# Mask added by TensorE to both sets of scores, a new order of two int8 attentions, and a repacked projection, in a four-block transformer kernel

## Chip, cores and metric

The kernel runs on one core of one Trainium2 chip. The metric is the device time of one execution in microseconds. A core has TensorE (PE in the rows, its weight loads PEld), VectorE (DVE), ScalarE (ACT), GpSimd (POOL) and SyncE (SP), which only issues transfers here. Each engine works through its own list of instructions in order; semaphores alone tie the lists together.

## What is computed

x has 64 tiles (B = 64) of 128 tokens by 288 channels, 16 heads of 18. Four blocks follow one another; the change touches parts of the first and the last:

```python
# block L0, int8: a row-wise quantised self attention, then a masked cross attention
h = layer_norm(x, ln1);  q8, s, sm = quant_act(h)
a = attn(q, k, v);       x = x + quant_linear(quant_act(a), wo1)
h = layer_norm(x, ln2);  q = quant_linear(quant_act(h), wq2)
logits = q @ k / sqrt(18) + mask          # mask: one 128x128 matrix per tile, the same for all heads
p = softmax(logits);     x = x + quant_linear(quant_act(p @ v), wo2)
# block L3: fake quantisation needs the least and largest element of all q, k and v first
n1 = _ln(h);  q, k, v = n1 @ Wq1, n1 @ Wk1, n1 @ Wv1     # second time: k, v = ctx @ Wk2, ctx @ Wv2
```

All of it is float32, except that the quantised rows and the int8 weights travel as bfloat16 integers.

## The kernel before

The program is a row of stages, each one an `nc.Block` in which every engine runs its own loop over the 64 tiles: weight rounding, `contexts8` (keys and values of the cross attention), `int8("self8")`, `int8("cross8")`, `feed8`, `contexts`, `vip` twice, then `project`, `row_sums` and `attention("round")` twice, and `feed3`. Stages don't overlap.

**`int8`** (line 1222 on) is software-pipelined by hand. `sweep6` calls `body(i, ...)` of each engine for i from -4 to 64, and one body touches several tiles: it starts the layer norm of tile i+4 (flag N4), rounds the rows of tile i+3 (N), projects tile i+2 (F), makes the scores of tile k = i+1 (S), exponentiates tile i (A) and finishes tile j = i-1 (T_). Per tile the heads go through this:

- VectorE takes mean and variance (`norm_vector_a`), GpSimd the inverse root (`norm_pool_a`), VectorE centres and scales (`norm_vector_b`, line 346), GpSimd applies gain and shift (`norm_pool_b`, lines 351 and 353), VectorE finds the row's largest magnitude and scales (`round_vector`, lines 364 to 370), ScalarE rounds (`round_scalar`, line 377), GpSimd adds six columns for the zero points (`round_pool`).
- TensorE turns the rows (line 423), projects them (line 1501) into bank 4 (and 5), VectorE scales the result (`tmp`, line 1379), GpSimd adds the bias into `hd` (line 1334).
- TensorE turns the heads (line 1463) and makes the scores with queries on the partitions, banks 0 to 3 (line 1512). VectorE takes the row maximum (line 1391), negated, into a spare column of each head of `hd`. These heads with their maximum are turned again (top turn, line 1463) and copied by ScalarE (`mT`, line 1452), and a second product makes the scores with keys on the partitions, the maximum already subtracted, in the same banks 0 to 3 (line 1487). ScalarE's one exponential of 128x2048 makes `P` from them (line 1427).
- TensorE multiplies with the values into bank 6 (line 1532), ScalarE copies that (`oT`), TensorE turns it back, VectorE divides and rounds, TensorE turns (line 423) and projects (line 1541), VectorE adds the residual (`y`, lines 1399 and 1401), GpSimd adds the bias into x (line 1347).

In `cross8` the mask comes in both orientations, `mask[:, w, 0]` and `mask[:, w, 1]`, multiplied by sqrt(18) on GpSimd (line 1324). For the maximum it is added by VectorE into an SBUF tile `ms` of 128x2048 (line 1386), from which the maximum is taken. For the second product it is added by TensorE: a matmul with the identity and the mask broadcast over four heads starts each of the four banks (`all_masks`, line 1469), and the product accumulates onto it. Two banks are done behind the values, two behind the top turn:

```python
if S and not own:
    pe.wait_ge(*added.after(k))
    all_masks(w, 0, 2)
```

Banks 0 to 3 thus pass from scores to masks to transposed scores to the exponential and to the next scores.

**`project`** (line 1728 on) makes q, k and v of each tile and scans them for their extremes. Body i of TensorE turns the rows of tile i+2 (line 423) and then multiplies tile i+1 (line 1847): the contraction of 288 is cut in chunks of 128, 128 and 32 rows, the 864 output columns in two banks of 432 (with `cross` in 288, 144 and 432). ScalarE copies the 864 columns to `nat` (line 1818), VectorE takes the largest and least of it (lines 1798, 1799) and only then centres tile i+3 (line 346), GpSimd applies gain and shift (lines 351, 353), and the rows are ready to be turned.

## Time and profile before

| | us |
|---|---|
| median of 3 runs (8240.69 to 8246.87) | 8245.11 |
| the profiled execution, its own time | 8249.38 |
| its span, first to last instruction | 8247.6 |
| busy in the span: PE / DVE / ACT / POOL | 6470.4 / 4192.3 / 3546.1 / 2274.6 |
| `int8("self8")`, first to last exponential | 427.1 to 1186.5 |
| `int8("cross8")`, first to last exponential | 1239.2 to 2130.9 |
| `project`, first and second, first to last `nat` copy | 4675.8 to 5019.2, 5949.3 to 6316.9 |

The windows of rows 1 below are `self8`, `cross8` (both from first to last exponential) and 200 us of the rounded attention. A group row of the trace gives line, engine and operation, output and inputs, shapes and count, and durations; a timeline row gives start, duration, engine, line, operation, and in brackets how long the engine was idle before and what ended that. A float32 matmul shows as two records. Rows that follow each other on one line are merged into one with a count; the end of a matmul is modelled, so the distance to the next start is the better price.

### The profile page before, as it was taken

Reading aid. Unit: us, or ns where it says so; the run is one execution under the profiler, and the core shown is the slowest. Engines: PE = TensorE matmul, PEld = TensorE weight load, DVE = VectorE, ACT = ScalarE, POOL = GpSimd, SP = SyncE. Lnnn points to the kernel's source line nnn. Section 1 sums busy time; section 2 is a strip of 40 time slices with the busy share of each in tenths; the row PEclk is TensorE's granted clock in tenths of the full one; section 3 lists DMA queues with packets and bytes.
Section 4 is the critical chain, followed back from the end, with each engine's and each line's share of the span. In section 5 each row is a group of like instructions: output and inputs, shape, how many; then the busy total and the mean of one; then the engine's idle time right before and its main releaser. Section 6 shows DMA issues by size and latency. Waiting matters only on the chain. (4 is left out here: it accounts for less than half of the span.)

```text
span 8247.6 us, 174508 instructions
## 1 busy us (share of the span) xinstructions
PE 6470.4 (78%) x58488; PEld 4015.2 (49%) x58488; DVE 4192.3 (51%) x7952; ACT 3546.1 (43%) x8906; POOL 2274.6 (28%) x3324
## 2 busy tenths in 40 slices
PE   3688878888788799999999994227797226779999
PEld 2455545555333466777777542114453113445445
DVE  4166656666688412433343355767644776711111
ACT  0155544444455213444444325986423996611111
POOL 0055544444355200000000144541134551111110
PEclk9778778888655699999999996559998558989999
DMA  4400001111000252111111122322232332200000
GB/s 136 133 1 0 0 9 40 37 39 37 21 0 0 80 193 88 37 36 40 37 37 36 50 82 95 111 93 71 68 109 104 109 113 62 66 28 9 11 9 12
DMA packets 353752, 461.48 MB, mean 56 GB/s; under 512 B 119680, under 2 KB 229312, under 8 KB 353376
## 3 DMA queue, kind: packets, MB, share of 16 engines
q1 hardware_dynamic: 353632, 459.90, 17.9%
q8 instruction: 73, 1.20, 0.1%
q14 instruction: 47, 0.39, 0.0%
HBM read 264.71 MB, written 195.05 MB: 56 GB/s over the span
## 5 line engine op out<-in xcount | busy, mean ns | idle before, releaser
L1998 ACT ACTIVATE junk<-ps,bias,const 128x128 bf16<-128x128 f32 x2048 | 959.4, 1367 | 6.2 <-DVE bias L1952 6.2
L1998 ACT ACTIVATION_READ_ACCUMULATOR junk<-ps,bias,const 128x1 f32 x2048 | 939.4, 1114 | 0.0
L2027 PE MATMUL ps<-kT,qT 32*128 32x128 bf16 x2048 | 155.5, 302 | 675.5 <-ACT qT L2011 440.0
L1934 POOL TENSOR_SCALAR nat<-nat,const 128x288 f32<-128x288 f32 x384 | 545.9, 1431 | 407.1 <-DMA nat<-qkv_dram 391.2
L2262 PE MATMUL ps<-actT,wu 128*128 128x512 f32 x1152 | 515.8, 599 | 3.4 <-ACT actT L2244 3.4
L2027 PEld LDWEIGHTS ps<-kT,qT 32*128 32x128 bf16 x2048 | 88.3, 126 | 742.7 <-ACT junk L1998 702.2
L1847 PE MATMUL ps<-wqkv,actT 128*128 128x432 f32 (+3 forms) x1152 | 446.8, 512 | 0.0
L1949 DVE TENSOR_REDUCE negm<-ps 128x8 f32<-128x1024 f32 x256 | 313.4, 1224 | 255.0 <-PE ps L2027 254.9
L2235 ACT ACTIVATE gel<-ps,bu 128x512 f32<-128x512 f32 x144 | 91.9, 684 | 808.1 <-PE ps L2269 808.1
L2548 POOL COPY row<-x 128x288 f32 (+1 forms) x128 | 54.6, 427 | 1295.5 <-PE ps L2660 1295.2
L2601 ACT ACTIVATE P<-ps 128x2048 f32<-128x2048 f32 x128 | 240.3, 1877 | 352.3 <-PE ps L2644 352.3
L2582 DVE TENSOR_REDUCE hq<-ps 128x16 f32<-128x960 f32 (+1 forms) x256 | 301.7, 1221 | 155.3 <-PE ps L2678 155.3
L351 POOL TENSOR_TENSOR row<-row,gain 128x288 f32<-128x288 f32 x320 | 253.2, 791 | 405.7 <-DVE row L346 405.7
L2723 PE MATMUL ps<-wo,oaT 128*128 128x288 f32 (+1 forms) x1280 | 360.2, 419 | 1.7 <-ACT oaT L2613 1.7
L2262 PEld LDWEIGHTS ps<-actT,wu 128*128 128x128 f32 x1152 | 214.2, 190 | 292.2 <-issue 286.7
L1818 ACT COPY nat<-ps 128x864 f32<-128x864 f32 x128 | 112.5, 879 | 564.6 <-PE ps L1847 564.6
L2294 PE MATMUL ps<-wd,hT 128*128 128x288 f32 x1152 | 310.5, 435 | 54.3 <-ACT actT L2244 45.9
L2203 DVE SCALAR_TENSOR_TENSOR hT<-ps,bu,gel 128x512 f32<-128x512 f32 x144 | 102.2, 747 | 475.5 <-ACT gel L2235 475.5
L423 PE MATMUL ps<-identb,na_int 128*128 128x128 bf16 (+1 forms) x576 | 105.0, 268 | 296.6 <-DVE tmp L1379 151.2
L969 PE MATMUL ps<-wo,oaT 128*128 128x288 f32 (+1 forms) x768 | 254.5, 453 | 83.8 <-ACT oaT L430 83.8
L2588 DVE TENSOR_TENSOR x<-ps,x 128x288 f32 (+1 forms) x128 | 58.6, 458 | 509.9 <-PE ps L2723 509.9
L1798 DVE TENSOR_REDUCE most<-nat 128x864 f32 (+1 forms) x128 | 134.8, 1053 | 348.8 <-ACT nat L1818 348.8
(280 smaller groups left out, 16090.3 us busy)
## 6 DMA issues: line engine op xcount, KB each, us to landing
qkv_dram<-nat SPq DMA_DIRECT2D x128, 432.0 KB, 2.4
nat<-qkv_dram SPq DMA_DIRECT2D x128, 432.0 KB, 3.3
v_dram<-vs SPq DMA_DIRECT2D x96, 512.0 KB, 3.0
q_dram<-hd SPq DMA_DIRECT2D x128, 384.0 KB, 2.4
hd<-q_dram SPq DMA_DIRECT2D x128, 256.0 KB, 2.6
kt_dram<-ks SPq DMA_DIRECT2D x96, 256.0 KB, 2.2
hv<-v_dram SPq DMA_DIRECT2D x128, 136.0 KB
hd<-v_dram SPq DMA_DIRECT2D x64, 256.0 KB, 2.7
```

Of the source, the lines that this page charges most:

```text
L351: g.tensor_tensor(s.row[:, u, :], s.row[:, u, :], s.gain[:], ALU.mult).then_inc(scaled.up(), 1)
L969: last = mm(ps[:, OUT, 0:C], oaT[0:kk, c, :], w8[0:kk, c, wc:wc + C] if quant else wo[0:kk, c, :], start=c == 0, stop=c == KC - 1, skip_gr ...
L1847: last = pe.matmul(ps[:, 4 + 2 * w + bank, x0 - lo_:x1 - lo_], src[0:kk, w, c, :], wq[0:kk, c, x0:x1], start=c == 0, stop=c == 2, skip_gro ...
L1934: last = g.tensor_scalar(r, r, const[:, 3 + m:4 + m], const[:, 8 + m:9 + m], ALU.mult, ALU.max)
L1949: v.tensor_reduce(negm[:, u, 8 * h:8 * h + 8].rearrange("p (b c) -> p b c", c=4), sc, X, ALU.max, negate=True).then_inc(maxed.up(), 1)
L1998: last = act.activation(junk[:, n, :], ps[:, 2 * h + b_, 128 * c:128 * c + 128], ACT.Exp, bias=bias[:, u, n:n + 1], scale=const[:, 6:7], a ...
L2027: last = pe.matmul(ps[:, j, 128 * c:128 * c + 128], qT[r, u, c, :], kT[r, u, c, :], start=True, stop=True, skip_group_check=True)
L2262: pe.matmul(ps[:, 2 + 2 * (f % 3) + half, :], wu[:, c, half * FF + 128 * f:half * FF + 128 * f + 128], actT[:, u, c, :], start=c == 0, sto ...
L2294: last = pe.matmul(ps[:, q % 2, 0:C], hT[:, u, f, 128 * q:128 * q + 128], wd[:, f, :], start=f == 0, stop=f == NF - 1, skip_group_check=True)
L2582: last = v.tensor_reduce(by_slot(hq[:, w, :, D + m:D + m + 1])[:, :, :, 0], ps[:, 0:4, :].rearrange("p j (c k) -> p j c k", c=4)[:, :, :, ...
L2601: act.activation(P[:].rearrange("p b q -> p (b q)"), ps[:, 0:4, :].rearrange("p b q -> p (b q)"), ACT.Exp, scale=1.0 / ROOT).then_inc(expe ...
L2723: last = mm(ps[:, 4, 0:C], oaT[0:kk, c, :], wo[0:kk, c, :], start=c == 0, stop=c == 4, skip_group_check=True)
```

## The change

1. `cross8`: VectorE's addition, the tile `ms` and the semaphore `added` go. TensorE lays the mask of the first orientation into all four banks ahead of the first product too, and the mask of the second orientation into all four banks behind the top turn.
2. `cross8`: the output half of a tile moves one iteration back (j = i-2 in place of i-1), with the product with the values of tile i-1 now between projection and scores; `sweep7` runs one iteration more. `P` has two buffers, in both kinds.
3. Both kinds: the statistics of the next layer norm move to the head of VectorE's and GpSimd's body, its second half ahead of the residual; the output projection moves behind the top turn on TensorE. In `self8` the tile lags and the place of the value product stay.
4. `project`: three groups of 288 columns, one for each of q, k, v, in banks of their own; the 32-row remainders of the three lie on partitions 0, 32 and 64, are held in a tile `wt`, and are multiplied last, one behind the other. ScalarE copies the remainder of the turned rows to three places (once for `cross`, where the host lays out the context so).

```diff
-        def sweep6(eng, body):
+        def sweep7(eng, body):
-                return [0 <= i + d < B for d in (4, 3, 2, 1, 0, -1)]
+                return [0 <= i + d < B for d in (4, 3, 2, 1, 0, -1, -2)]
...
-            for i in range(B - 4, B + 1):
+            for i in range(B - 4, B + 2):
...
-                P = sb(st, "P", [128, 16, 128])
+                P = sb(st, "P", [128, 2, 16, 128])
...
-                    ms = sb(st, "ms", [128, 16, 128])
...
   # GpSimd
+                            j, jw, O_ = (i - 1, w, T_) if own else (i - 2, u, U_)
+                            if own:
+                                rstd_of()
+                                rows_of()
+                                output_of()
+                            else:
+                                if S:
+                                    g.wait_ge(*mask_in.after(i + 1))
+                                    hold(g)
+                                    g.tensor_scalar(mask[:, w], mask[:, w], ROOT, None, ALU.mult).then_inc(mask_up.up(), 1)
+                                output_of()
+                                rstd_of()
+                                rows_of()
...
-                            if T_:
+                            if N4:
+                                norm_pool_b(g, i + 4, u, s)
+                            if O_:
                                 g.wait_ge(*y_res.after(j))
                                 g.tensor_tensor(xb(j), y[:], bo[:], ALU.add).then_inc(x_new.up(), 1)
-                            if N4:
-                                norm_pool_b(g, i + 4, u, s)
...
   # VectorE
+                            def rows_of():
+                                if N4:
+                                    norm_vector_a(v, i + 4, u, s)
+                                if N:
+                                    round_vector(v, i + 3, w, s.row[:, w, :], a, normed, n_amax, n_s, n_rs, n_round, n_int)
+                            if own:
+                                rows_of()
+                            if O_:
...
+                            if not own:
+                                rows_of()
...
-                                if not own:
-                                    v.wait_ge(*mask_up.after(k))
-                                    v.tensor_tensor(ms[:], ps[:, 0:4, :].rearrange("p b (c k) -> p (b c) k", c=4),
-                                                    mask[:, w, 0:1, :].broadcast_to((128, 16, 128)), ALU.add).then_inc(added.up(), 1)
-                                    v.wait_ge(*added.after(k))
-                                    src = ms[:].rearrange("p (j c) k -> p j c k", c=4)
...
                             if N4:
-                                norm_vector_a(v, i + 4, u, s)
-                            if T_:
+                                norm_vector_b(v, i + 4, u, s)
+                            if O_:
                                 v.wait_ge(*out_proj.after(j))
...
   # ScalarE
-                                if later(i, 1):
-                                    act.wait_ge(*valued.after(j))
-                                act.activation(P[:].rearrange("p b q -> p (b q)"), ...
+                                if later(i, 2):
+                                    act.wait_ge(*valued.after(i - 2))
+                                act.activation(P[:, u].rearrange("p b q -> p (b q)"), ...
...
   # TensorE
-                            if T_:
-                                pe.wait_ge(*o_up.after(j))
-                                head_turns(6, oT[:].rearrange("p c q -> p (c q)")).then_inc(o_turned.up(), 1)
+                            if T_ and own:
+                                turn_output(i - 1)
...
+                            if T_ and not own:
+                                values(i - 1, w)
                             if S:
                                 pe.wait_ge(*q_cols.after(k))
                                 pe.wait_ge(*(k_cols if own else k8_in).after(k))
                                 if A:
                                     pe.wait_ge(*exped.after(i))
+                                if not own:
+                                    pe.wait_ge(*mask_up.after(k))
+                                    all_masks(w, 0, 0, 4)
...
+                            if T_ and not own:
+                                turn_output(i - 1)
                             if N:
...
-                            if A:
+                            if A and own:
+                                values(i, u)
+                            if S:
+                                pe.wait_ge(*maxed_all.after(k))
+                                head_turns(TOP, hd[:, w, 0:H, :].rearrange("p h d -> p (h d)")).then_inc(top_turned.up(), 1)
                             if S and not own:
-                                pe.wait_ge(*added.after(k))
-                                all_masks(w, 0, 2)
-                            if T_:
+                                all_masks(w, 1, 0, 4)
+                            if O_:
                                 pe.wait_ge(*oa_up.after(j))
                                 ...
                                 last.then_inc(out_proj.up(), 1)
-                            if S:
-                                pe.wait_ge(*maxed_all.after(k))
-                                head_turns(TOP, ...).then_inc(top_turned.up(), 1)
-                            if S and not own:
-                                all_masks(w, 2, 4)
...
   # project
-                wq = sb(st, "wqkv", [128, NC, 3 * C])
+                wq = sb(st, "wqkv", [128, 2, 3 * C])
+                wt = sb(st, "wt", [96, C])
...
-                                turned_copy(act, actT[:, u], u, False, act_up)
+                                tail = ps[0:LAST, u, 256:384]
+                                for m in range(1 if cross else 3):
+                                    act.copy(actT[32 * m:32 * m + LAST, u, 2, :], tail)
+                                act.copy(actT[:, u, 0:2, :], ps[:, u, 0:256].rearrange("p (c q) -> p c q", c=2)).then_inc(act_up.up(), 1)
...
-                                for bank, lo_, hi_ in ((0, 0, 432), (1, 432, 864)):
-                                    spans = [(lo_, hi_)] if not cross or bank else [(0, C), (C, 432)]
-                                    for x0, x1 in spans:
-                                        src = ctxT if cross and x0 >= C else actT
-                                        for c, kk in chunks(C):
-                                            last = pe.matmul(...)
+                                for m in range(3):
+                                    src = ctxT if cross and m else actT
+                                    for c in range(2):
+                                        pe.matmul(ps[:, 2 + 3 * w + m, 0:C], src[:, w, c, :], wq[:, c, C * m:C * m + C],
+                                                  start=c == 0, stop=False, skip_group_check=True)
+                                for m in range(3):
+                                    r = slice(32 * m, 32 * m + LAST)
+                                    last = pe.matmul(ps[:, 2 + 3 * w + m, 0:C], (ctxT if cross and m else actT)[r, w, 2, :], wt[r, :],
+                                                     start=False, stop=True, skip_group_check=True)
```

## Rows read from the trace of the kernel before

**Rows 1.** Windows: length, busy PE, PEld, DVE, ACT, POOL, then PEclk, DMA share, GB/s.

```profile
427.10:1186.50 759.40, 625.00 (x7972) 419.04 (x7972) 511.88 (x1107) 395.30 (x806) 389.00 (x735) 0.80 0.00 0
1239.20:2130.90 891.70, 761.80 (x8042) 456.93 (x8042) 602.04 (x1105) 363.05 (x743) 351.10 (x672) 0.86 0.13 38
...
5600.00:5800.00 200.00, 157.44 (x1908) 98.62 (x1908) 150.06 (x288) 127.86 (x217) 28.70 (x36) 1.00 0.25 71
```

**Rows 2.** One line's instructions: exponentials of self8, cross8; nat copies of both projections.

```profile
L1427 ACT ACTIVATE P<-ps x64: 1877/1877/1878, 427.1 to 1186.5; 128x2048 f32<-128x2048 f32 x64
...
L1427 ACT ACTIVATE P<-ps x64: 1877/1877/1877, 1239.2 to 2130.9; 128x2048 f32<-128x2048 f32 x64
...
L1818 ACT COPY nat<-ps x64: 878/878/879, 4675.8 to 5019.2; 128x864 f32<-128x864 f32 x64
...
L1818 ACT COPY nat<-ps x64: 878/879/881, 5949.3 to 6316.9; 128x864 f32<-128x864 f32 x64
```

**Rows 3.** Timeline of VectorE in one iteration of self8.

```profile
802.48 0.45 DVE L364 TENSOR_REDUCE na_amax<-row 128x1 f32<-128x288 f32 x1 [2.32 <-POOL row L353]
...
805.58 1.24 DVE L1379 SCALAR_TENSOR_TENSOR tmp<-ps,na_s,swr 128x432 f32<-128x432 f32 x2
...
806.73 2.28 DVE L1391 TENSOR_REDUCE hd<-ps 128x16 f32<-128x2048 f32 x1
...
808.93 0.45 DVE L329 BATCH_NORM_STATS2 stat<-x 128x6 f32 x1
...
809.83 0.46 DVE L1399 TENSOR_TENSOR y<-ps,swo 128x288 f32<-128x288 f32 x1
...
810.87 0.91 DVE L346 TENSOR_SCALAR row<-x,mom,rstd 128x288 f32 x1
```

**Rows 4.** One line's instructions, self8: line 346, durations min/median/max in ns.

```profile
L346 DVE TENSOR_SCALAR row<-x,mom,rstd x58: 416/425/906, 459.0 to 1151.0; 128x288 f32 x56, 128x288 f32<-128x288 f32 x2
```

**Rows 5.** Timeline of one iteration of cross8: the chain through banks 0 to 3.

```profile
1707.55 1.88 ACT L1427 ACTIVATE P<-ps 128x2048 f32<-128x2048 f32 x1 [0.55 <-PE ps L1487]
...
1709.57 1.17 PE L1512 MATMUL ps<-kT,qT 18*128 18x128 f32 x32 [1.03 <-DMA kT<-kt_dram]
...
1710.97 2.28 DVE L1386 TENSOR_TENSOR ms<-ps,mask 128x2048 f32<-128x2048 f32 x1
...
1713.29 2.29 DVE L1391 TENSOR_REDUCE hd<-ms 128x16 f32<-128x2048 f32 x1
...
1713.87 3.22 PE L1469 MATMUL ps<-mask,identf 128*128 128x512 f32 x4
...
1716.92 0.63 PE L1541 MATMUL ps<-w,oaT 128*128 128x288 bf16 x3
...
1717.49 0.66 PE L1463 MATMUL ps<-identf,hd 128*128 128x128 f32 x4
...
1717.98 1.88 PE L1469 MATMUL ps<-mask,identf 128*128 128x512 f32 x4
...
1719.70 0.60 PE L1463 MATMUL ps<-identf,hd 128*128 128x128 f32 x4
...
1721.55 1.88 ACT L1427 ACTIVATE P<-ps 128x2048 f32<-128x2048 f32 x1 [0.55 <-PE ps L1487]
```

**Rows 6.** Window (columns as in rows 1) inside the first mask block.

```profile
1713.85:1714.55 0.70, 0.70 (x5) 0.50 (x2) 0.70 (x1) 0.57 (x1) 0.00 (x0) 0.50 0.00 0
```

**Rows 7.** Timeline of the first projection: two nat copies and the turn between.

```profile
4850.48 0.88 ACT L1818 COPY nat<-ps 128x864 f32<-128x864 f32 x1 [4.22 <-PE ps L1847]
...
4855.73 0.54 PE L423 MATMUL ps<-identf,row 128*128 128x128 f32 x3
...
4861.41 0.88 ACT L1818 COPY nat<-ps 128x864 f32<-128x864 f32 x1 [4.23 <-PE ps L1847]
```

**Rows 8.** Timeline: 288-column records of the second projection; 32-row remainders in `contexts`.

```profile
6102.29 1.81 PE L1847 MATMUL ps<-wqkv,actT 128*128 128x288 f32 x6
...
2851.46 0.77 PE L2426 MATMUL ps<-wvs,ctxF 32*128 32x288 f32 x8
```

More of the change, by code:

```diff
@@ L1464, in head_turns, with all_masks, body, turn_output @@
                             return last
-                        def all_masks(w, lo_, hi_):
+                        def all_masks(w, way, lo_, hi_):
                             for jj in range(lo_, hi_):
                                 mm(ps[:, jj, :].rearrange("p (c q) -> p c q", c=4), identf[:],
-                                   mask[:, w, 1:2, :].broadcast_to((128, 4, 128)), start=True, stop=False, skip_group_check=True)
-                        def body(i, u, N4, N, F, S, A, T_):
-                            k, w, j, f = i + 1, 1 - u, i - 1, i + 2
+                                   mask[:, w, way:way + 1, :].broadcast_to((128, 4, 128)), start=True, stop=False, skip_group_check=True)
+                        def body(i, u, N4, N, F, S, A, T_, U_):
+                            k, w, f = i + 1, 1 - u, i + 2
+                            j, jw, O_ = (i - 1, w, T_) if own else (i - 2, u, U_)
+                            def turn_output(m):
+                                pe.wait_ge(*o_up.after(m))
+                                head_turns(6, oT[:].rearrange("p c q -> p (c q)")).then_inc(o_turned.up(), 1)
+                            def values(m, mu):
+                                pe.wait_ge(*exped.after(m))
+                                pe.wait_ge(*(headed if own else v8_in).after(m))
+                                if later(m, 1):
+                                    pe.wait_ge(*o_done.after(m - 1))
+                                for jj in range(4):
+                                    for c in range(4):
+                                        last = mm(ps[32 * c:32 * c + HP, 6, 128 * jj:128 * jj + 128], hd[:, mu, 2 * H + 4 * c + jj, :],
+                                                  P[:, mu, 4 * jj + c, :], start=True, stop=True, skip_group_check=True)
+                                last.then_inc(valued.up(), 1)
                             if S:
```

114 lines of the change are left out of this document (52 added, 62 removed).

## The prediction

> **What bounds the kernel now.** The stages don't overlap, so each is read by itself: first its length per tile, then what its slowest engine waits for. Only `self8`, `cross8` and the two `project` stages are edited. First to last of 64 equal instructions [rows 2] gives, over 63 steps, 759.4/63 = 12.05 us per tile in `self8`, 891.7/63 = 14.15 in `cross8`, 343.4/63 = 5.45 in the first projection and 367.6/63 = 5.83 in the second. No engine is full in the int8 stages: TensorE is busy 625.0 of 759.4 us and 761.8 of 891.7, VectorE 511.9 and 602.0 [rows 1]. So a loop of waits sets the pace, and a busy share prices nothing.
>
> In `self8` VectorE goes from the row maximum at 802.48 without a real pause to the end of the score maximum near 809.0, then statistics, residual, centring until about 811.8 [rows 3]. It had stood idle 2.32 us ahead of 802.48 until GpSimd's shift. Centring comes last in its body and the normed row is wanted first in the next one; GpSimd's residual, gain and shift, three operations of 0.8 us in series, stand between. That is the loop.
>
> In `cross8` the loop is banks 0 to 3 [rows 5]: exponential 1707.55, scores 1709.57, VectorE's mask addition 1710.97, maximum 1713.29 to 1715.58, top turn only at 1717.49 because TensorE is in the first two masks and the output projection, two more masks 1717.98, turn of the next heads 1719.70, scores, next exponential 1721.55. The steps are 2.02 + 1.40 + 2.32 + 4.20 + 0.49 + 1.72 + 1.85 = 14.00 us. Every TensorE item in it is on the path.
>
> In the first projection [rows 7] the copy `nat` starts at 4850.48, and 5.25 us later (copy, two scans, centring, gain, shift) a turn starts at 4855.73; 5.68 us on, after the turn and a tile's products, the copy of the next tile but one starts at 4861.41. The round trip covers two tiles: (5.25 + 5.68)/2 = 5.46, which is the 5.45 measured. So there the VectorE/GpSimd chain already binds together with TensorE; shortening the matmuls alone gives back half.
>
> **`self8`.** Statistics move to the head of VectorE's body, centring ahead of the residual, so gain and shift run while VectorE does the residual, and GpSimd's residual comes behind them. The 2.32 us wait goes. Late next is VectorE itself. From the end of the maximum: centring 0.42 beside TensorE; top turn 0.49 and output projection 0.57 + 0.11 to its result, 0.05 for the handover, so `y` can start at +1.22 (prices of [rows 5]); residual 809.83 to 810.87, 1.04; statistics 808.93 to the next step, 0.80 of work; both rounding chains 802.48 to 805.58, 3.10; `tmp` 1.15; maximum 2.28 [rows 3]. Sum 9.59, I take **9.6**. Cover: after the same maximum TensorE does 8 head turns (about 0.95), the second scores, and the exponential starts at +3.4, ends at +5.3; scores can be read at +6.7, while VectorE comes to them only at +7.3. GpSimd has 389.0/63 = 6.2 us of work [rows 1]; its shift ends at +2.3, and is wanted at +3.0: 0.7 us to spare, the smallest margin. The second `P` takes away no wait that was last. Gain 2.45 x 63 = **154 us**. Below 9.4 it can't come, since VectorE's steps without any wait are 8.8; above, I take 11.0 if GpSimd (it now adds the values' bias, which waits for the value product, ahead of gain and shift) makes the row late again by its 0.7 and as much more.
>
> Here centring runs beside GpSimd: it took 0.91 us in the row shown, against a median of 0.425 [rows 3, 4]. The Trainium skill (GPSIMD Engine Reference, Key points) says that GpSimd and VectorE share SBUF interfaces, with contention for VectorE's two-port modes; by that every tile would pay 0.48 us. The sum stays as it is either way, since 0.42 and 0.91 both end ahead of +1.22.
>
> **`cross8`.** Removed: VectorE's addition, 2.32. Moved off the path: the value product, which now lies under the exponential (VectorE's rounding chains were under it already). Added: four masks between exponential and scores, where banks 0 to 3 are in use until then, so nothing can hide them; and all four of the other orientation behind the top turn, where two were. A mask is two records; four records from 1717.98 to 1719.70 are 0.43 each at the high clock [rows 5], so four masks are 3.44. New loop: 2.02 + 3.44 + scores to maximum 1.25 (1.17 plus handover; VectorE is free now) + 2.34 + top turn 0.49 + 3.44 + output projection 0.57 + 1.85 = 15.40; with 0.1 for changes of array shape **15.5**. Check of the cover: VectorE's chains end 3 us before the scores, GpSimd's mask scaling about 0.9 us before TensorE, which now waits for it itself, wants it. SyncE's load of values waits for the value product, now in the next body, but has over a period until use, and the key and mask loads queued behind it wait for a later event anyway. Loss 1.35 x 63 = 85, plus one more body at the end, about 7 us: **92 us**. The bounds: with the scores-to-maximum step at the old 1.40, 15.6; with slow masks, see the rival.
>
> Clock: the first mask block ran at 1.2 GHz (granted 0.50 [rows 6]) and took 3.22 us, the second 1.88 [rows 5]; ahead of the first TensorE had idled between its short pieces while the rows were rounded. The new body leaves it about 1.7 idle of 15.5, 11%; the rounded attention is granted 1.00 while TensorE is busy 157 of 200 us, idle 21% [rows 1]. So I take the high clock, 2.4 GHz, in both int8 stages. The Trainium skill (TensorE: Matmul & The Clock Gate, What's actually happening) says low is the default and activity releases it: the same direction as these rows for this change, but it gives no price.
>
> **Projections.** Columns per chunk of 128 rows stay: 12 records of 288 columns at 0.24 (0.43 x 288/512) are 2.90; the shape changes once and back, 0.15 to 0.3 (six such records with both changes took 1.81, against 1.45 at 0.24 each); remainders now lie on three row groups, and four such, 8 records of 288 columns, took 0.77 together [rows 8]. That makes 3.8 of products against 5.68 - 0.28 (turn) - 0.26 (to the copy) = 5.14. Round trip: 5.25 + (0.28 + 3.8 + 0.26) = 9.59 over two tiles, **4.8** per tile, now in both. The second was TensorE-bound at 5.83 and gains more. Gains 0.65 x 63 + 1.03 x 63 = 41 + 65 = **106 us**. Two more copies of the remainder on ScalarE are off the path: it works under 2.5 us of 4.8. Bounds: 4.1 if only TensorE's 3.8 + 0.28 counted; 5.1 if the remainders ran one after another (6 x 0.24 = 1.44).
>
> **The sum.** -154 + 92 - 106 = -168 us. The profiled execution is 8249.4 (span 8247.6), 4 us above the median of 8245.1; from the median 8077, which I round to **8080**.
>
> **Rivals.**
> - *The projections go all the way to TensorE's 4.1.* The round trip would have to be shorter than read. Against it: it reproduces 5.45 to 0.01. A further 0.7 x 126 = 88: 7992.
> - *A new wait in `self8`.* GpSimd's values' bias or the handovers hold it at 11.0. For it: the margin is 0.7 us only. 1.4 x 63 = 88 back: 8168.
> - *The clock stays low in one mask block.* If pauses in each `cross8` body still lead to 1.2 GHz as [rows 6] shows, eight records at that rate cost 3.4 more on the path, each body: +217, 8297, slower than before. It decides from 2.7 us per body on (168/63). Against it: rows 1 and the shorter pauses.
> - *The `self8` reordering buys nothing* (another loop near 12 behind the one read): 8080 + 154 = 8234, no change.
>
> **How the numbers follow.** About 0.2%, 16.5 us, is what a measurement of this kernel can tell from no change. Forecast 0.65, projections in full 0.11, new wait 0.13: all faster, 0.89. Nothing in `self8` 0.05: same. Low clock 0.06: slower. The range takes in the first two rivals and the bounds of the costs: 7985 to 8180; the two last rivals, 0.11, lie outside.
>
> **What would show it.** Exponentials of `self8` 9.6 us apart, row maximum no longer idle before; of `cross8` 15.5 apart, eight mask records on either side in 3.5 each, the maximum waiting for TensorE and VectorE idle some 3 us; `nat` copies 4.8 apart, the turn still waiting for GpSimd's shift. PEclk near 1.0 in both int8 stages. Wrong would be: `cross8` at or under 14.15 (then the masks hide somewhere), `nat` copies 4.1 apart, or first mask blocks of 6 to 7 us.

## The result, and the profile after

The changed kernel takes 8197.44 us (median of 3 runs, 8180.46 to 8198.31) against 8245.11: ratio 0.9937, 95% interval 0.9914 to 0.9959. That is faster by 0.6%, 48 us where 165 had been forecast, and the time lies outside the range given, 7985 to 8180. The profiled execution is the lowest of the three, 8180.46, 17 us under their median, with a span of 8178.7; all terms below are taken between its span and the 8247.6 of before, 68.9 us.

**The stages.** Exponentials of `self8` and `cross8` and the `nat` copies of both projections, first to last of 64, as in [rows 2]:

```profile
L1449 ACT ACTIVATE P<-ps x64: 1877/1877/1879, 428.2 to 1078.3; 128x2048 f32<-128x2048 f32 x64
...
L1449 ACT ACTIVATE P<-ps x64: 1877/1878/1884, 1133.7 to 2165.5; 128x2048 f32<-128x2048 f32 x64
...
L1856 ACT COPY nat<-ps x64: 879/879/879, 4710.0 to 5011.1; 128x864 f32<-128x864 f32 x64
...
L1856 ACT COPY nat<-ps x64: 879/879/880, 5939.1 to 6254.6; 128x864 f32<-128x864 f32 x64
```

| stage | before, us per tile | forecast | after | change over 63 steps |
|---|---|---|---|---|
| `self8` | 12.05 | 9.6 | 10.32 | -109.3 (forecast -154) |
| `cross8` | 14.15 | 15.5 | 16.38 | +140.1 (forecast +85, and 7 for the extra body) |
| first projection | 5.45 | 4.8 | 4.78 | -42.3 (forecast -41) |
| second projection | 5.83 | 4.8 | 5.01 | -52.1 (forecast -65) |
| all else | | | | -5.3 |

Windows over the same four stretches, with the columns of [rows 1]:

```profile
428.20:1078.30 650.10, 557.07 (x7972) 380.53 (x7973) 542.15 (x1101) 388.17 (x805) 391.91 (x732) 0.92 0.00 0
1133.70:2165.50 1031.80, 922.27 (x8507) 519.64 (x8506) 463.48 (x1032) 348.63 (x738) 347.83 (x666) 0.94 0.12 33
4710.00:5011.10 301.10, 258.83 (x1320) 174.33 (x1319) 180.49 (x307) 122.55 (x312) 142.16 (x242) 1.00 0.23 93
5939.10:6254.60 315.50, 273.21 (x1320) 179.43 (x1320) 180.45 (x307) 84.31 (x187) 142.13 (x242) 0.97 0.35 127
```

The column to look at is the third from the end. The granted clock rose from 0.80 and 0.86 to 0.92 and 0.94 in the int8 stages, but not to the 1.00 that the forecast took; and the second projection has 0.97 where it had 1.00 before.

**`self8`.** One iteration at the high clock (start, duration, engine, line, what it was idle for), to be held against [rows 3]:

```profile
801.50 0.46 DVE L1416 TENSOR_TENSOR y<-ps,swo 128x288 f32<-128x288 f32 x1 [0.45 <-PE ps L1580]
802.01 0.79 POOL L353 TENSOR_TENSOR row<-row,shift 128x288 f32<-128x288 f32 x1
802.11 1.01 DVE L1418 SCALAR_TENSOR_TENSOR y<-y,ta_s,x 128x288 f32<-128x288 f32 x1
...
803.75 0.45 DVE L364 TENSOR_REDUCE na_amax<-row 128x1 f32<-128x288 f32 x1
...
808.09 2.28 DVE L1408 TENSOR_REDUCE hd<-ps 128x16 f32<-128x2048 f32 x1
...
810.29 0.86 DVE L346 TENSOR_SCALAR row<-x,mom,rstd 128x288 f32 x1
...
811.59 0.46 DVE L1416 TENSOR_TENSOR y<-ps,swo 128x288 f32<-128x288 f32 x1 [0.44 <-PE ps L1580]
...
```

The row maximum at 803.75 shows no idle time any more, so the 2.32 us wait is gone and VectorE sets the pace, as forecast. But from `y` to `y` it is 811.59 - 801.50 = 10.09 us even at the high clock. The half microsecond over 9.6 is in one instruction: the residual (line 1418) takes 1.01 us where it took 0.52 before. It starts 0.10 us behind GpSimd's shift (802.11 and 802.01). Over the whole stage, min/median/max in ns:

```profile
L346 DVE TENSOR_SCALAR row<-x,mom,rstd x60: 417/852/932, 435.1 to 1046.0; 128x288 f32 x56, 128x288 f32<-128x288 f32 x4
...
L1418 DVE SCALAR_TENSOR_TENSOR y<-y,ta_s,x x62: 517/1010/1135, 446.9 to 1077.4; 128x288 f32<-128x288 f32 x62
```

Centring too has gone from the median of 425 in [rows 4] to 852, as the forecast had feared, and there it costs nothing: `y` still waits 0.44 us for the output projection behind it.

**`cross8`.** The chain through banks 0 to 3, against [rows 5]:

```profile
1593.34 1.88 ACT L1449 ACTIVATE P<-ps 128x2048 f32<-128x2048 f32 x1 [0.55 <-PE ps L1526]
...
1595.32 3.67 PE L1492 MATMUL ps<-mask,identf 128*128 128x512 f32 x8 [0.54 <-DMA kT<-kt_dram]
...
1598.92 1.17 PE L1555 MATMUL ps<-kT,qT 18*128 18x128 f32 x32
...
1600.16 2.29 DVE L1408 TENSOR_REDUCE hd<-ps 128x16 f32<-128x2048 f32 x1 [3.02 <-PE ps L1555]
...
1602.51 0.66 PE L1486 MATMUL ps<-identf,hd 128*128 128x128 f32 x4 [1.17 <-DVE hd L1408]
1603.00 3.60 PE L1492 MATMUL ps<-mask,identf 128*128 128x512 f32 x8
...
1606.43 0.63 PE L1580 MATMUL ps<-w,oaT 128*128 128x288 bf16 x3
1607.00 0.66 PE L1486 MATMUL ps<-identf,hd 128*128 128x128 f32 x4
...
1608.83 1.88 ACT L1449 ACTIVATE P<-ps 128x2048 f32<-128x2048 f32 x1 [0.55 <-PE ps L1526]
```

Exponential to exponential is 1608.83 - 1593.34 = 15.49 us: the 15.5 of the forecast, with eight records on each side in 3.6 each. (The first row names a transfer as what ended the 0.54 us; that came long before, and what ended it is the exponential, which ends at 1595.22.) The mean of the stage is 16.38. Most of the rest lies in bodies such as this one. The eight records in the timeline, and a window in them:

```profile
1555.24 4.74 PE L1492 MATMUL ps<-mask,identf 128*128 128x512 f32 x8
```

```profile
1554.90:1557.00 2.10, 2.10 (x6) 1.07 (x5) 0.00 (x0) 0.59 (x1) 1.38 (x2) 0.50 0.00 0
```

The same eight records take 4.74 us in place of 3.60, since they ran at a granted 0.50, 1.2 GHz, from their start at 1555.24 until 1557.5. The clock records of the trace have 34 such stretches in this stage, 116 us together (before: 54, 256 us). In `self8` they have 21, of which 98 us lie in the stage (before: 62, 303 us). The body shown has two pauses of TensorE, 0.54 us ahead of the first masks and 1.17 us ahead of the top turn. In the slow body the clock fell towards the end of the second one, at 1554.1; the top turn starts at 1554.33.

**Projections.** Two round trips of the first one, against [rows 7]:

```profile
4853.69 0.88 ACT L1856 COPY nat<-ps 128x864 f32<-128x864 f32 x1 [2.54 <-PE ps L1887]
4853.79 3.08 PE L1883 MATMUL ps<-wqkv,actT 128*128 128x288 f32 x12
...
4856.79 0.76 PE L1887 MATMUL ps<-wt,actT 32*128 32x288 f32 x6
...
4857.77 0.88 ACT L1856 COPY nat<-ps 128x864 f32<-128x864 f32 x1 [2.13 <-PE ps L1887]
...
4858.94 0.54 PE L423 MATMUL ps<-identf,row 128*128 128x128 f32 x3 [1.39 <-POOL row L353]
```

Twelve records in 3.0 us and the three remainders in 0.76 make 3.8, as forecast. From the copy at 4853.69 to the turn at 4858.94 it is 5.25 us, and the turn waits 1.39 us for GpSimd's shift. In the second projection one body's products ran at the low clock at 6042, and a window of 20 us there shows it:

```profile
6040.00:6060.00 20.00, 17.22 (x81) 11.36 (x76) 10.27 (x19) 5.38 (x12) 9.32 (x16) 0.91 0.31 107
```

### The profile page after: what moved, and what is told of

Read it like the earlier page. It is cut to its first block and busy times, and to the rows that moved or that the text cites. A ratio compares the mean times of both kernels' runs of the same rounds, so it can differ in the third digit from the quotient of the medians.

```text
span 8178.7 us, 176333 instructions
## 1 busy us (share of the span) xinstructions
PE 6356.5 (78%) x59384; PEld 4051.8 (50%) x59384; DVE 4089.8 (50%) x7888; ACT 3573.0 (44%) x9034; POOL 2279.8 (28%) x3324
## 5 line engine op out<-in xcount | busy, mean ns | idle before, releaser
L1492 PE MATMUL ps<-mask,identf 128*128 128x512 f32 x1024 | 510.3, 645 | 33.4 <-DMA kT<-kt_dram 17.2
L1408 DVE TENSOR_REDUCE hd<-ps 128x16 f32<-128x2048 f32 x128 | 292.6, 2286 | 215.5 <-PE ps L1555 215.5
L1492 PEld LDWEIGHTS ps<-mask,identf 128*128 128x128 f32 x1024 | 204.8, 211 | 260.3 <-issue 219.2
L1486 PE MATMUL ps<-identf,hd 128*128 128x128 f32 x1280 | 232.6, 322 | 99.8 <-DVE hd L1408 98.4
```

Source lines behind the costliest of these rows:

```text
L1408: v.tensor_reduce(by_slot(hd[:, w, 0:H, D:D + 1])[:, :, :, 0], src, X, ALU.max, negate=True).then_inc(maxed_all.up(), 1)
L1492: mm(ps[:, jj, :].rearrange("p (c q) -> p c q", c=4), identf[:], mask[:, w, way:way + 1, :].broadcast_to((128, 4, 128)), start=True, stop= ...
```

## The experiments

The theory after the result has three parts: (a) in `cross8` the masks cost what was forecast, and low-clock stretches after TensorE's pauses cost the rest; (b) in `self8` the residual is held up by GpSimd's shift beside it, and low-clock stretches cost the rest; (c) the projections are set by their round trip. Rivals: another wait behind the changed order in either stage; the cost of `cross8` is its new order (lag of the output, place of the value product), not the masks; the projections are bound by TensorE. All ratios are to the kernel before on the same chip. Three chips were used, and the median of the kernel before was 8240.4, 8244.3 and 8247.5 us on them, for the first four, the next four and the last two kernels below `changed`. The table has us per tile as above, with the granted clock of the stretch in brackets.

| kernel | median us | ratio, 95% interval | `self8` | `cross8` | proj. 1 | proj. 2 |
|---|---|---|---|---|---|---|
| before | 8245.1 | 1 | 12.05 (0.80) | 14.15 (0.86) | 5.45 | 5.83 |
| changed | 8197.4 | 0.9937, 0.9914 to 0.9959 | 10.32 (0.92) | 16.38 (0.94) | 4.78 | 5.01 (0.97) |
| old `cross8` | 8016.5 | 0.9728, 0.9712 to 0.9744 | 10.21 (0.95) | 14.15 (0.85) | 4.78 | 4.80 |
| mask on VectorE | 7991.9 | 0.9697, 0.9680 to 0.9713 | 10.21 (0.95) | 13.62 (0.87) | 4.78 | 4.80 |
| filler in `cross8` | 8113.7 | 0.9838, 0.9822 to 0.9855 | 10.21 (0.95) | 15.54 (1.00) | 4.78 | 4.80 |
| no gain and shift | 8180.2 | 0.9924, 0.9907 to 0.9940 | 10.23 (0.88) | 16.33 (0.95) | 4.78 | 5.04 (0.97) |
| early centring | 8124.9 | 0.9870, 0.9840 to 0.9901 | 10.19 (0.95) | 16.33 (0.95) | 4.31 | 4.41 |
| projection alone | 8133.1 | 0.9870, 0.9853 to 0.9886 | 12.02 (0.80) | 14.13 (0.86) | 4.78 | 4.80 |
| all three | 7941.9 | 0.9634, 0.9618 to 0.9650 | 9.95 (1.00) | 14.10 (0.90) | 4.31 | 4.33 |
| no gain and shift, filler | 8127.8 | 0.9850, 0.9834 to 0.9867 | 9.54 (0.99) | 16.48 (0.94) | 4.78 | 4.80 |
| filler early | 7867.9 | 0.9538, 0.9522 to 0.9554 | 9.95 (1.00) | 12.96 (1.00) | 4.31 | 4.33 |
| no `cross8` filler | 7909.7 | 0.9586, 0.9570 to 0.9602 | 10.00 (0.99) | 13.62 (0.87) | 4.31 | 4.33 |

**Old `cross8`.** The changed kernel, with `cross8` built by the code of before and everything else new.

```diff
+        def int8_one(kind, eps):      # int8 and sweep6 of the kernel before
...
-            int8("cross8", eps2)
+            int8_one("cross8", eps2)
```

> The changed kernel with the masked cross attention of the kernel before (VectorE adds the mask for the maximum, outputs one tile behind, one P buffer); self attention and projections stay as changed. Theory: the whole loss of the change sits in this stage, 16.38 us per tile against 14.15, so putting it back gives 2.23 x 63 = 140 us: about 8055 us, and the self attention stays at 10.3 us per tile. Rival: the predicted price of the new cross attention, 92 us, was right and the missing gain was lost elsewhere: about 8105 us.

The stage is back at 14.15 and the kernel at 0.9728, so the rest of the change was worth 2.7%. The stage itself accounts for 140 us, as expected; the median fell by 181 (8197.4 - 8016.5), 39 more than expected. Of those 7 lie in `self8`, 13 in the second projection, neither of which this run changes, and 17 between the profiled execution of the changed kernel and its median.

**Mask on VectorE.** The new order of `cross8` stays (output one iteration later, value product between projection and scores, two buffers of `P`); only the mask for the maximum goes back.

```diff
+                                if not own:
+                                    v.tensor_tensor(ms[:], ps[:, 0:4, :]..., mask[:, w, 0:1, :]..., ALU.add).then_inc(added.up(), 1)
...
-                                if not own:
-                                    pe.wait_ge(*mask_up.after(k))
-                                    all_masks(w, 0, 0, 4)
...
+                            if S and not own:
+                                pe.wait_ge(*added.after(k))
+                                all_masks(w, 1, 0, 2)
                             if S:
                                 pe.wait_ge(*maxed_all.after(k))
                                 head_turns(TOP, ...)
                             if S and not own:
-                                all_masks(w, 1, 0, 4)
+                                all_masks(w, 1, 2, 4)
```

> The changed kernel, but in the cross attention VectorE adds the mask for the maximum again, and two of TensorE's four masks lie under the maximum, two behind the top turn; all else of the new order stays. Theory (a sum of waits through banks 0 to 3): 1.98 + 1.24 + 2.32 + 2.34 + 0.50 + 1.72 + 0.57 + 1.9 = 12.6 us per tile at the high clock, 13.8 at most with the low-clock spells of the kernel before: 7960 to 8035 us. Rival: the new order itself is what costs (outputs a tile later, value product ahead of the scores), and the mask on TensorE is hidden: then above 15 us per tile and no more than 80 us gained, 8115 us or more.

13.62 us per tile, inside the 12.6 to 13.8 expected, and under the 14.15 of before although its clock is just as low (0.87 and 0.86): the new order is a gain of 0.54 x 63 = 34 us, and the masks on TensorE are the whole loss. Its mask blocks still run slowly (timeline, start and duration):

```profile
1509.83 3.17 PE L1501 MATMUL ps<-mask,identf 128*128 128x512 f32 x4
...
1513.28 1.88 PE L1501 MATMUL ps<-mask,identf 128*128 128x512 f32 x4
```

**Filler in `cross8`.** The changed kernel, plus one matmul of 512 columns whose result nobody reads, issued in TensorE's pause ahead of the top turn.

```diff
+                            if S and not own:
+                                mm(ps[:, TOP, :]..., identf[:], mask[:, w, 0:1, :].broadcast_to((128, 4, 128)), start=True, stop=True, ...)
                             if S:
                                 pe.wait_ge(*maxed_all.after(k))
```

> The changed kernel with one more matmul in the cross attention: a mask product into bank 5, which is free then, ahead of TensorE's wait for the maximum; its result is overwritten by the top turn. It adds 0.86 us of TensorE work per tile inside a pause of 1.2 us. Theory: the 0.8 us per tile between the sum of steps (15.56) and the mean (16.38) are spells of the 1.2 GHz clock that follow these pauses; with the pause filled the spells become few and the stage goes to 15.6 to 15.8 us per tile, 35 to 50 us less: about 8150 us. Rival: another wait (the key and mask loads that the trace names ahead of the first mask) makes the 0.8: the stage stays at 16.4 or gets longer, 8197 us or more.

There is more work on TensorE, and the stage is 53 us shorter: 15.54 per tile, a little under the 15.6 to 15.8 expected. (The median fell by 84 us; as with the old `cross8`, 20 of the rest lie in `self8` and the second projection, which this run doesn't change.) Its window, then the filler in the timeline:

```profile
1125.40:2104.30 978.90, 935.73 (x8633) 510.25 (x8631) 463.38 (x1032) 348.25 (x739) 347.38 (x667) 1.00 0.12 35
```

```profile
1600.17 1.12 PE L1573 MATMUL ps<-mask,identf 128*128 128x512 f32 x2
```

One low stretch is left of 34. This is the difference between 15.5 and 16.4, and it leaves nothing for another wait, the rival.

**No gain and shift in `self8`.** GpSimd's two operations in the self attention are cut to one column of 288; the other 287 columns of the normed row are left without gain and shift.

```diff
-                                norm_pool_b(g, i + 4, u, s)
+                                g.tensor_tensor(s.row[:, u, 0:1], s.row[:, u, 0:1], s.gain[:, 0:1], ALU.mult)...
+                                g.tensor_tensor(s.row[:, u, 0:1], s.row[:, u, 0:1], s.shift[:, 0:1], ALU.add)...
```

> The changed kernel with GpSimd's gain and shift in the self attention cut to one column of 288 (the other columns are left without gain and shift). Theory: VectorE's residual takes 1.01 us in place of 0.52 and its centring 0.85 in place of 0.42 because GpSimd works on SBUF beside them; without the shift beside it the residual is back at 0.52, and the stage goes from 10.3 to 9.8 us per tile, about 8165 us. Rival: the instruction is long at this place for a reason of its own (reading what was just written): it stays near 1.0 and the stage at 10.3, 8197 us.

The contention is shown, and the time doesn't come: 10.23 per tile where 9.8 was expected. The residual over the stage, then `y` of two iterations in the timeline, then the window of the stage:

```profile
L1423 DVE SCALAR_TENSOR_TENSOR y<-y,ta_s,x x63: 517/518/520, 443.6 to 1077.2; 128x288 f32<-128x288 f32 x63
```

```profile
801.82 0.46 DVE L1421 TENSOR_TENSOR y<-ps,swo 128x288 f32<-128x288 f32 x1 [1.87 <-PE ps L1585]
...
811.30 0.46 DVE L1421 TENSOR_TENSOR y<-ps,swo 128x288 f32<-128x288 f32 x1 [0.45 <-PE ps L1585]
```

```profile
424.90:1069.20 644.30, 578.65 (x7972) 394.00 (x7972) 506.48 (x1101) 389.43 (x805) 320.03 (x732) 0.88 0.00 0
```

The residual is 518 ns throughout and this body 9.48 us long, but the stage mean is 10.23. The low clock took 154 us of the stage in 43 stretches, against 98 us in 21 with gain and shift. (Four kernels whose `self8` is that of the changed kernel had 65 to 68 us of it and 10.19 to 10.21 per tile; against them nothing at all was won.) So the clock took back what VectorE had won; that the cause is the other spacing of work and pause in a shorter body is argued and not shown. (b) needed the run without gain and shift and with a filler, below.

**Early centring.** In `project` VectorE centres between its two scans.

```diff
                                 v.tensor_reduce(at(top_), src, X, ALU.max)
-                                v.tensor_reduce(at(low), src, X, ALU.min).then_inc(scanned.up(), 1)
                             if N:
                                 norm_vector_b(v, i + 3, 1 - u, s)
+                            if A:
+                                v.tensor_reduce(at(low), src, X, ALU.min).then_inc(scanned.up(), 1)
```

> The changed kernel with one instruction moved: in `project` VectorE centres tile i+3 between its two scans, not behind both. Theory (the round trip copy, scans, centring, gain, shift, turn, products covers two tiles and sets the pace): it is shorter by one scan of 0.97 us. The trip was 5.25 + 4.3 in the trace of the changed kernel; now (5.25 - 0.97 + 4.3)/2 = 4.3 us per tile in both projections instead of 4.78 and 5.01, so 0.48 x 63 + 0.7 x 63 = about 70 us less if the second loses its low-clock stretches too, 60 if not: 8197 - 65 = 8130. Rival (TensorE or the banks set the pace in the new projection): 4.78 stays, 8197. `self8` and `cross8` as in the changed kernel, 10.3 and 16.4.

4.31 per tile in the first, 4.41 in the second: the round trip was the bound. A scan moved out of it (1.05 us long, 0.97 to the next start) is worth half of that per tile. The median is 8124.9 against an expected 8130.

**Projection alone.** The kernel before, with nothing but the new `project` and the host's layout of the context.

```diff
+        def project(cross, n, const):      # as in the changed kernel, with wt and three groups of 288
...
-            o[:, :k, c, :] = a[:, :, 128 * c:128 * c + k].transpose(0, 2, 1)
+            for p in range(0, 128, k):
+                o[:, p:p + k, c, :] = a[:, :, 128 * c:128 * c + k].transpose(0, 2, 1)
```

> The kernel before with the new projection alone (three groups of 288 columns, remainders on three row groups, the context laid out so); both int8 stages are those of before. Theory (the stages are independent, the parts add up): projections 4.78 and 4.8 to 5.0 us per tile, `self8` 12.05 and `cross8` 14.15 as before; -42 - 60 = about -102 against before, 8240 - 102 = 8138. Rival (part of the gain booked for the projections came from elsewhere, or other stages shift by it): more than 20 us away from that.

The median is 8133.1 against an expected 8138: the projections are worth 108 us by their stages and 111 by the medians, and the int8 stages keep their 12.0 and 14.1. The second projection is at 4.80 here, without the low stretches of the changed kernel.

**All three.** Mask on VectorE, early centring, a filler in `self8` ahead of the turn of the rows, and one in `cross8` ahead of the wait for VectorE's addition:

```diff
+                            if T_ and own:
+                                if later(i - 1, 1):
+                                    pe.wait_ge(*y_sw.after(i - 2))
+                                mm(ps[:, 7, :]..., identf[:], identf[:]..., start=True, stop=True, ...)
                             if N:
                                 pe.wait_ge(*n_cor.after(i + 3))
...
                             if S and not own:
+                                mm(ps[:, TOP, :]..., identf[:], mask[:, w, 0:1, :]..., start=True, stop=True, ...)
                                 pe.wait_ge(*added.after(k))
```

> The changed kernel with the mask for the maximum back on VectorE (as in the run with the mask on VectorE), a filler matmul of TensorE in its pause in `cross8` ahead of the wait for VectorE's addition and one in `self8` ahead of the wait for the output's scale, and the order of the run with the early centring in `project`. Theory (what is left of slow matmuls comes from TensorE's pauses; a filler in the pause holds the clock at 2.4 GHz): `cross8` 13.62 to about 12.7 us per tile, `self8` 10.2 to 10.1, projections 4.3: 7992 - 58 - 6 - 60 = about 7870. Rival (with VectorE in the loop of `cross8` the fillers hold TensorE up, or the clock falls all the same): `cross8` at or above 13.5, 7930 or more.

`self8` and the projections came as expected, `cross8` did not: 14.10, worse than without a filler (13.62). The rival held here. Timeline:

```profile
1505.68 2.02 PE L1584 MATMUL ps<-mask,identf 128*128 128x512 f32 x2
...
1507.49 2.73 PE L1501 MATMUL ps<-mask,identf 128*128 128x512 f32 x4
...
1510.06 0.60 PE L1495 MATMUL ps<-identf,hd 128*128 128x128 f32 x4
```

VectorE's addition was done at 1506.02, its maximum at 1508.35. The filler itself ran at the low clock (2.02 us for what takes 1.0 to 1.1 at the high one), held the masks to 1507.49 and so the top turn to 1510.06, 1.7 us behind the maximum. It stood behind the long pause (1.12 us, in which TensorE waits for the rows), not in it. The whole came to 7941.9 us against about 7870.

**No gain and shift, filler.** The run without gain and shift in `self8` (again 287 of 288 columns left out), plus the same `self8` filler.

> The run without gain and shift in the int8 stages (287 of 288 columns of the row left out on GpSimd, in `self8`), plus a filler matmul of TensorE in its pause in `self8`, ahead of the wait for the output's scale. Theory (two things keep `self8` from 9.6: VectorE's residual at twice its length beside GpSimd's shift, and slow matmuls after TensorE's pause; with both gone nothing is left): 9.5 to 9.6 us per tile, low-clock stretches nearly gone; 8180 - 40 = about 8140 with `cross8` at 16.3. Rival (another wait holds `self8` at 10.2 whatever the clock): 10.2 stays, 8180.

9.54 per tile, and no low stretch begins in the stage (the 0.99 of the window is the rest of one that began before it):

```profile
427.30:1028.50 601.20, 574.97 (x8096) 378.23 (x8095) 526.36 (x1101) 387.84 (x805) 323.03 (x732) 0.99 0.00 0
```

The four kernels with and without each cost settle `self8`: 10.32 as changed (10.19 to 10.21 in the four others that have it alike), 10.23 without the contention alone, 9.95 without the low clock alone, 9.54 without both. With the clock held, the contention is 9.95 - 9.54 = 0.41 us per tile over the stage. Away from its first and last bodies the exponentials are 10.05 and 9.56 us apart on average, and the difference, 0.49, is what the residual itself lost (1010 - 518 ns). With the contention present, the low clock is 10.32 - 9.95 = 0.37, or 0.25 against the four others. (The whole came to 8127.8, not 8140, mostly since the second projection was at 4.80 too.)

**Filler early.** As all three, with the `cross8` filler ahead of the wait for the rows, in the long pause.

```diff
+                            if S and not own:
+                                mm(ps[:, TOP, :]..., identf[:], identf[:]..., start=True, stop=True, ...)
                             if N:
                                 pe.wait_ge(*n_cor.after(i + 3))
...
                             if S and not own:
-                                mm(ps[:, TOP, :]..., identf[:], mask[:, w, 0:1, :]..., start=True, stop=True, ...)
                                 pe.wait_ge(*added.after(k))
```

> As the run with all three, but the filler matmul of `cross8` is issued in the 1.1 us in which TensorE waits for GpSimd's rows, ahead of their turn, not behind the turns and ahead of the wait for VectorE's addition, where it had taken 2.0 us at the low clock and pushed the masks and the top turn 1.8 us back. Theory (the pause before the turn lets the clock fall; work in it holds the clock, and there it is covered): `cross8` about 12.7 us per tile, low-clock stretches nearly gone; 7942 - 88 = about 7855. Rival (a filler cannot hold the clock in this order): 13.6 or more per tile as without one, 7910 or more.

It takes 12.96 us per tile and 7867.9 us in all, a ratio of 0.9538: the best of all, better than before by 4.6%. Windows of the int8 stages, then the timeline of one body of `cross8`:

```profile
425.30:1052.40 627.10, 581.46 (x8096) 372.22 (x8095) 551.41 (x1101) 387.43 (x805) 391.33 (x732) 1.00 0.00 0
1102.20:1918.70 816.50, 724.64 (x8129) 413.15 (x8127) 602.19 (x1095) 348.29 (x738) 347.64 (x666) 1.00 0.15 42
```

```profile
1507.81 1.02 PE L1568 MATMUL ps<-identf 128*128 128x512 f32 x2
1509.08 0.44 PE L423 MATMUL ps<-identb,na_int 128*128 128x128 bf16 x3 [0.25 <-POOL na_int L387]
...
1510.24 1.98 PE L1501 MATMUL ps<-mask,identf 128*128 128x512 f32 x4 [0.33 <-DVE ms L1412]
...
1513.06 1.88 PE L1501 MATMUL ps<-mask,identf 128*128 128x512 f32 x4
```

The filler takes 1.02 us and the wait that was 1.12 is 0.25; it delays nothing, and the first mask block takes 1.98 us where it took 3.17. TensorE now waits for VectorE on both sides of it. The expected 12.7 was 0.26 too low. Place is not the only difference to the filler of the run with all three: this one multiplies the identity by itself, that one took the mask. No run parts the two, but that the late one lay behind the pause and on the path is read from the rows above.

**No `cross8` filler.** The same kernel without that filler.

```diff
-                            if S and not own:
-                                mm(ps[:, TOP, :]..., identf[:], identf[:]..., start=True, stop=True, ...)
```

> As the run with all three, without any filler in `cross8`: the mask for the maximum on VectorE, the filler in `self8`, the early centring in `project`. Theory (parts add up): `self8` 9.95, `cross8` 13.62, projections 4.3: 7942 - 0.48 x 63 = about 7912. Rival (the filler of `cross8` had paid for something, its 14.1 came from elsewhere): 7935 or more.

13.62 per tile and 7909.7 us against an expected 7912: the parts add up, and the early filler is worth 0.66 x 63 = 41 us by itself.

## Why the forecast was wrong, point by point

**Sum of the errors.** Forecast -168, measured -68.9; the error of 99 us is +45 in `self8`, +55 in `cross8` (140 against 85), +12 in the projections, and -12 in all else (it held 7 us for the extra body and gave back 5; not followed further).

**"So I take the high clock, 2.4 GHz, in both int8 stages": the step that failed most.** It was argued from a share: TensorE idle 11% of a `cross8` body, against 21% in the rounded attention at a granted 1.00. The share was forecast right (922.27 busy of 1031.8, 11% idle) and says nothing of the clock. The changed `cross8` is idle less than the rounded attention and still has 34 low stretches. It is worth (16.38 - 15.54) x 63 = 53 us there by the filler run, (10.32 - 9.95) x 63 = 23 in `self8`, and some 8 in the second projection, where it wasn't foreseen at all (five bodies with a low stretch take 7.44 us where their neighbours take 5.75): 84 us in all. With the 26 of the next point that makes 110, from which the 12 in all else go off. The Trainium skill (TensorE: Matmul & The Clock Gate, A second HAM failure mode: psum-queue depth-cycling) describes a kernel whose matmul groups are parted by frequent short idle times, and whose clock therefore swings between its two levels. The traces agree: no pause in the body of `cross8` shown is longer than 1.17 us, and the clock fell 34 times. The prediction had weighed only the section on what releases the clock. Pauses alone don't decide it either: with the early filler four of 0.25 to 0.50 us are left in a body, and the stage is at 1.00.

**The residual at 1.04 us in `self8`: mis-sized.** The term covered `y` and residual, 0.60 and 0.44 from start to start, without a GpSimd operation begun ahead of the residual. The new order puts GpSimd's shift exactly there and the pair takes 1.54 (801.50 to 803.04, where the statistics start). The forecast's own times said so: it had the shift end at +2.3, 0.8 us long, and `y` start at +1.22, so the residual fell inside the shift. It weighed this contention for centring, where it is hidden (right: 852 ns, no cost), but not for the instruction on the path that the same reordering moves beside GpSimd. The section of the Trainium skill that it went by (GPSIMD Engine Reference, Key points) names VectorE with two SBUF inputs beside the two-port modes, and the residual has two. By the two runs with the clock held it costs 0.41 x 63 = 26 us. The Trainium skill (SBUF — State Buffer, SBUF: two separate sides) says that GpSimd and a VectorE operation with two SBUF inputs exclude each other, and whichever starts second waits for the other to finish. The trace agrees in who loses: the residual reads `y` and x, starts 0.10 us after the shift and ends 0.32 us after it (803.12 and 802.80), while the shift keeps its 0.79. In size it is less than a full wait, which would have ended the residual at 802.80 + 0.52 = 803.32.

**The rest of `self8`: right.** The wait for the shift is gone and VectorE sets the pace: 9.54 with both costs away, against 9.6. That the second `P` does not matter was not tried by itself.

**`cross8`: mechanism and price right.** 15.5 forecast, 15.49 in the body shown, 15.54 on average with the clock held. The point that it costs more than it saves was right too; only its true alternative was missed. In the new order and with the clock held, the mask for the maximum takes 15.54 per tile on TensorE and 12.96 on VectorE, a difference of 2.6 us. The 1.35 of the forecast is another comparison: a new loop at the high clock against the old order, whose first mask block ran slowly.

**Projections: right in the first, 0.21 us short in the second.** They take 4.78 and 4.80 in five of the kernels with that code, bounded by the round trip, not by TensorE; 4.31 after one scan left it. In the changed kernel the second takes 5.01: 8 of these 13 us are the low stretches; the rest is 0.19 us in every second body (5.75 against 5.56) at a recorded full clock, and stays open.

**The rivals.** The low clock in one mask block of every body did not happen, but there were 34 low stretches in 64 bodies, and they cost 0.84 us per body on average, below the 2.7 from which it would have decided. "A new wait in `self8`" named the wrong place: GpSimd's row was in time; it was VectorE that was slow beside it. The projections did not go to 4.1.

**Left open.** No run shows why the second projection has five or six low stretches in two of the kernels and none in five others with the same code there, or why with early centring it takes 4.41 in one kernel and 4.33 in three others. Nor is it known why `self8` differs by 0.1 us between kernels that have it alike; the clock was low for 98 us of it in the changed kernel, in part by a long stretch that was under way as the stage began, and for 65 to 68 in the four others. How far the pattern of pauses sets the clock was only tried with fillers.

## What to carry to other kernels

Before forecasting a gain on a chain with TensorE in it, write down the granted clock of each stretch before, and assume that a shorter or merely different body can lose to the clock what it won: here a cut of 0.5 us per tile on VectorE brought 0.1 at most (10.32 to 10.23) until the clock was held. Then try one dummy matmul inside the pause, ahead of the wait: in both int8 stages it kept the granted clock at 1.00 and made the stage shorter (10.32 to 9.95 and 13.62 to 12.96 us per tile). Behind the pause of `cross8` it ran slowly itself (2.02 us) and was on the path. And when an order is changed, list what each moved instruction will run beside: here a GpSimd addition begun just ahead of VectorE's two-input residual doubled the latter (518 to 1010 ns).

## What the hardware showed that was not expected

- More work on TensorE made the kernel faster: 126 filler records in `cross8` took the stage from 1031.8 to 978.9 us, and in the order with VectorE's mask from 857.9 to 816.5.
- A filler of the same shape lost 30 us where another won 41 (14.10 and 12.96 against 13.62). The losing one was issued 3.6 us behind the start of the scores, after the pause, the winning one 1.6 us behind it, in the pause.
- VectorE's residual with two SBUF inputs: 518 ns alone, 1010 beside GpSimd's shift (medians). Centring, one large input: 422 or 425 alone, 852 beside a GpSimd addition. GpSimd's own operations stayed at 0.80 us in both cases.
- 32-row remainders on three row groups: six records of 288 columns took 0.76 us, 0.13 each, against 0.25 each for the 128-row records before them.
